# A new layout of projections, logits, shifts and maxima over the steps of a strip in halo attention

### What does this kernel compute?

```python
q = einsum('bchw,oc->bohw', x, q_weight)            # in blocks of 8x8
kv = einsum('bchw,oc->bohw', x, kv_weight)          # padded by 3, in windows of 14x14
attn = einsum('bnqd,bnkd->bnqk', q, k) * SCALE
attn = attn + pos_embed_rel(q, height_rel, width_rel)
attn = softmax(attn, axis=-1)
out = einsum('bnqk,bnkd->bnqd', attn, v)
return x + out                                      # x enters _gn before the projections
```

### What was edited?

`plan` assigns the tasks to other steps. All four query tasks of a strip are now two strips ahead ("Q", 2) and stand in steps 7, 9, 10 and 11, where two of them were in steps 0 and 1 of the strip before theirs. The logits move from steps 2 and 3 to 1 and 2, the first key group from steps 6 and 7 to 0 and 3, the second from 9 and 10 to 5 and 6, the last values from step 5 to 0, the turnings from steps 4 and 11 to 3 and 10. The maxima follow a table instead of a rule, with two blocks in steps 8 and 9. SyncE stores both query groups late in a strip and issues both loads at the head of the next. The same loops over `MAXIMA` stand on VectorE (not shown), and the prologue takes 9 blocks of maxima instead of 8.

```diff
 def plan(t):
     steps = [[] for _ in range(TILES)]
-    steps[0] = [("Q", 1, 1, 0)]
-    steps[1] = [("Q", 1, 1, 1)]
-    steps[2] = [("B", 1, 0, 0), ("B", 1, 0, 1)]
-    steps[3] = [("B", 1, 1, 0), ("B", 1, 1, 1)]
-    steps[4] = [("N", 0, 1), ("V", 1, 0)] + ([("W", 1, 0)] if t == NB - 1 else [])
-    steps[5] = [("V", 0, 3)] + ([("W", 0, 3)] if t == 0 else [])
-    steps[6] = [("K", 2, 0, 0)]
-    steps[7] = [("K", 2, 0, 1)]
-    steps[8] = [("V", 1, 1)] + ([("W", 1, 1)] if t == NB - 1 else []) + ([("Z", 0)] if t == NB - 2 else [])
-    steps[9] = [("K", 2, 1, 0)]
-    steps[10] = [("K", 2, 1, 1)]
-    steps[11] = [("N", 1, 0), ("Q", 2, 0, 0)]
-    steps[12] = [("V", 1, 2)] + ([("W", 1, 2)] if t == NB - 1 else []) + [("Q", 2, 0, 1)] \
-        + ([("Z", 1)] if t == NB - 2 else [])
+    top, edge = t == 0, t == NB - 2
+    low = t == NB - 1
+    steps[0] = [("V", 0, 3)] + ([("W", 0, 3)] if top else []) + [("K", 2, 0, 0)]
+    steps[1] = [("B", 1, 0, 0), ("B", 1, 0, 1)]
+    steps[2] = [("B", 1, 1, 0), ("B", 1, 1, 1)]
+    steps[3] = [("N", 0, 1), ("K", 2, 0, 1)]
+    steps[4] = [("V", 1, 0)] + ([("W", 1, 0)] if low else [])
+    steps[5] = [("K", 2, 1, 0)]
+    steps[6] = [("K", 2, 1, 1)]
+    steps[7] = [("Q", 2, 0, 0)]
+    steps[8] = [("V", 1, 1)] + ([("W", 1, 1)] if low else []) + ([("Z", 0)] if edge else [])
+    steps[9] = [("Q", 2, 0, 1)]
+    steps[10] = [("N", 1, 0), ("Q", 2, 1, 0)]
+    steps[11] = [("Q", 2, 1, 1)]
+    steps[12] = [("V", 1, 2)] + ([("W", 1, 2)] if low else []) + ([("Z", 1)] if edge else [])
     return steps
...
        ("K", 1, 0, 0), ("K", 1, 0, 1), ("K", 1, 1, 0), ("K", 1, 1, 1),
        ("B", 0, 0, 0), ("B", 0, 0, 1), ("B", 0, 1, 0), ("B", 0, 1, 1),
        ("W", 0, 0), ("W", 0, 1), ("W", 0, 2), ("V", 0, 0), ("V", 0, 1), ("V", 0, 2),
-       ("N", 0, 0), ("Q", 1, 0, 0), ("Q", 1, 0, 1)]
+       ("N", 0, 0), ("Q", 1, 0, 0), ("Q", 1, 0, 1), ("Q", 1, 1, 0), ("Q", 1, 1, 1)]
 NPRO = len(PRO)
 PLANS = [plan(t) for t in range(NB)]
 AT = {}
...
-LEAD = 5
-
-
-def max_of(s):
-    if s < NB - 8:
-        return 0, s + 8
-    return (1, s - LEAD) if s >= LEAD else None
+AHEAD = 9
+MAXIMA = {0: [(0, 9)], 1: [(0, 10)], 2: [(0, 11)], 6: [(1, 0)], 7: [(1, 1)], 8: [(1, 2), (1, 3)], 9: [(1, 4), (1, 5)],
+          10: [(1, 6)], 11: [(1, 7)], 12: [(1, 8)]}
 def build(nc, x, wq, wk, wv, relr, masks_c, keyhot_c, bhot_c, ident_c, mean8_c, out):
...
             move_b(0, 0, PROAT["B", 0, 0, 1], 144)
             move_b(0, 1, PROAT["B", 0, 1, 1], 160)
             move_shift(0, 0, PROAT["N", 0, 0], 192)
+            store_q(0, PROAT["Q", 1, 0, 1], 208)
+            store_q(1, PROAT["Q", 1, 1, 1], 224)
             with sp.Fori(0, IMGS) as b:
                 p0 = sp.snap(b * TASKS)
                 s0 = sp.snap(b * (NB * STEPS))
-                n0 = sp.snap(b * (16 * (10 * NB + 2)) + 192)
+                n0 = sp.snap(b * (16 * (10 * NB + 2)) + 224)
                 for t in range(NB):
                     now, nxt = t % 2, (t + 1) % 2
                     n = n0 + 16 * (10 * t + (2 if t == NB - 1 else 0))
-                    store_q(0, p0 + at(t - 1, ("Q", 2, 0, 1)), n + 16)
                     sp.wait_ge(st_done, s0 + (t * STEPS + 1))
                     sp.sem_inc(passed_sp, 1)
                     load_q(nxt, 0)
-                    store_q(1, p0 + at(t, ("Q", 1, 1, 1)), n + 32)
                     load_q(nxt, 1)
-                    move_b(nxt, 0, p0 + at(t, ("B", 1, 0, 1)), n + 48)
-                    move_b(nxt, 1, p0 + at(t, ("B", 1, 1, 1)), n + 64)
-                    move_shift(now, 1, p0 + at(t, ("N", 0, 1)), n + 96)
-                    move_k((t + 2) % NB, 0, p0 + at(t, ("K", 2, 0, 1)), n + 112)
+                    move_b(nxt, 0, p0 + at(t, ("B", 1, 0, 1)), n + 16)
+                    move_b(nxt, 1, p0 + at(t, ("B", 1, 1, 1)), n + 32)
+                    move_shift(now, 1, p0 + at(t, ("N", 0, 1)), n + 64)
+                    move_k((t + 2) % NB, 0, p0 + at(t, ("K", 2, 0, 1)), n + 80)
+                    move_k((t + 2) % NB, 1, p0 + at(t, ("K", 2, 1, 1)), n + 96)
                     if t == NB - 2:
-                        move_z(0, p0 + at(t, ("Z", 0)), n + 128)
+                        move_z(0, p0 + at(t, ("Z", 0)), n + 112)
                         n = n + 16
-                    move_k((t + 2) % NB, 1, p0 + at(t, ("K", 2, 1, 1)), n + 128)
-                    move_shift(nxt, 0, p0 + at(t, ("N", 1, 0)), n + 160)
+                    store_q(0, p0 + at(t, ("Q", 2, 0, 1)), n + 112)
+                    move_shift(nxt, 0, p0 + at(t, ("N", 1, 0)), n + 144)
+                    store_q(1, p0 + at(t, ("Q", 2, 1, 1)), n + 160)
                     if t == NB - 2:
                         move_z(1, p0 + at(t, ("Z", 1)), n + 176)
             for g in range(GROUPS):
...
                         pe.wait_ge(moved_k[g], 2 * MK)
                         pe.wait_ge(moved_b[g], MB)
                     pe.wait_ge(moved_z, 2 * MZ)
-                    for m in range(8):
+                    for m in range(AHEAD):
                         maxima(0, m, 2 * m)
                 if k == 0:
                     pe.wait_ge(xs_ready, 4)
...
                             pe.wait_ge(moved_s, h0 + (2 * t + s // 6 + 1) * MS)
                         for g in range(GROUPS):
                             scores(t, s, g, s0 + (STEPS * t + 2 * s + g))
-                        block_of = max_of(s)
-                        if block_of is not None:
-                            ahead, m = block_of
-                            if ahead and m == 0:
-                                for g in range(GROUPS):
-                                    pe.wait_ge(moved_q[g], q0 + (t + 2) * MQ)
-                                    pe.wait_ge(moved_b[g], b0 + (t + 2) * MB)
-                                    pe.wait_ge(moved_k[g], k0 + (t + 2) * MK)
-                                if t == NB - 1:
-                                    pe.wait_ge(moved_z, z0 + 4 * MZ)
-                            maxima((t + ahead) % NB, m, m0 + (24 * t + 24 * ahead + 2 * m))
+                        for k, (ahead, m) in enumerate(MAXIMA.get(s, [])):
+                            if k == 0:
+                                if ahead and m == 0:
+                                    for g in range(GROUPS):
+                                        pe.wait_ge(moved_b[g], b0 + (t + 2) * MB)
+                                        pe.wait_ge(moved_k[g], k0 + (t + 2) * MK)
+                                    if t == NB - 1:
+                                        pe.wait_ge(moved_z, z0 + 4 * MZ)
+                                maxima((t + ahead) % NB, m, m0 + (24 * t + 24 * ahead + 2 * m))
                         for item in PLANS[t][s]:
                             task(t, item, p0 + at(t, item), at(t, item),
                                  {"x": x0 + (4 + t + (1 if t >= NB - 2 else 0)),
                                   "q": q0 + (t + 2) * MQ,
                                   "m": m0 + (24 * t + (24 if item == ("N", 0, 1) else 36))})
+                        for k, (ahead, m) in enumerate(MAXIMA.get(s, [])):
+                            if k == 1:
+                                maxima((t + ahead) % NB, m, m0 + (24 * t + 24 * ahead + 2 * m))
                         for g in range(GROUPS):
                             if s % 4 == 0 and g == 0:
                                 first = "V" if t else "W"
```

### Where does the old version spend its time?

How to read it: one execution, slowest core, us unless ns; L and a number is a source line. 1 busy time by engine, 2 the same in 40 slices (tenths; PEclk the granted TensorE clock), 3 DMA queues, 4 the chain that set the end, 5 groups by cost and what they waited for, 6 DMA issues and landing times.

```text
span 6640.7 us, 312242 instructions
## 1 busy us (share of the span) xinstructions
PE 5200.5 (78%) x134837; PEld 3948.4 (59%) x134837; DVE 3580.2 (54%) x6371; ACT 2252.0 (34%) x4702; POOL 1805.8 (27%) x1704
## 2 busy tenths in 40 slices
PE   0078888888878888788888888788888888888887
PEld 0056666666666666666666666666666666666665
DVE  5645555555545555555555555555555555455554
ACT  0023333333333333333333333333333333333333
POOL 2212232222222223223232222222232232323232
PEclk9989999898989898888989998898999899898988
DMA  7644444434444444444444444444444443434444
GB/s 266 254 128 127 127 134 132 133 120 134 127 137 123 126 131 134 135 123 137 123 140 120 132 132 126 140 121 138 122 131 136 129 135 120 146 116 136 124 131 129
DMA packets 406404, 905.67 MB, mean 136 GB/s; under 512 B 54197, under 2 KB 262399, under 8 KB 404735
## 3 DMA queue, kind: packets, MB, share of 16 engines
q1 hardware_dynamic: 359103, 652.71, 32.0%
q0 software_dynamic: 45888, 232.32, 11.2%
HBM read 564.44 MB, written 320.41 MB: 133 GB/s over the span
## 4 chain that ended last, share of the span: by engine, by line
PE 44%; DMA 33%; issue 8%; DVE 6%; SPq 5%; ACT 2%; POOL 1%; DVEq 0%; ACTq 0%; POOLq 0%
PE pvb L629 10%; DMA qs<-q_mem 6%; PE proj L521 6%; PE stb L606 6%; PE mxb L594 6%; DMA q_mem<-qnat 5%; DMA k_mem<-knat 5%; DMA b_mem<-qnat 5%; PE proj L551 5%; PE stb L611 5%; DMA bl<-b_mem 4%; PE proj L533 4%; PE proj L503 4%; DMA s_mem<-nmt 3%; DVE vt L826 3%
## 5 line engine op out<-in xcount | busy, mean ns | idle before, releaser
L769 ACT ACTIVATE prob<-stb 128x512 f32<-128x512 f32 (+1 forms) x2496 | 1288.7, 562 | 1699.3 <-PE stb L611 1697.3
L914 DVE TENSOR_REDUCE nm<-mxb 128x2 f32<-128x392 f32 x2320 | 1202.0, 560 | 883.0 <-PE mxb L594 882.1
L459 POOL TENSOR_TENSOR ostage<-osc,ostage 128x256 f32<-128x256 f32 x576 | 421.5, 732 | 3779.3 <-DVE osc L924 3777.2
L629 PE MATMUL pvb<-prob,vt 128*32 128x64 f32 (+1 forms) x27648 | 1156.3, 254 | 92.7 <-issue 90.5
L629 PE MATMUL pvb<-prob,ones 128*32 128x64 f32 (+1 forms) x27648 | 1128.5, 250 | 67.9 <-issue 67.7
L606 PE MATMUL stb<-bl,bhot 66*64 66x512 f16 (+1 forms) x4992 | 998.7, 399 | 232.0 <-DMA bl<-s_mem 206.1
L920 DVE RECIPROCAL rr<-pvb 128x256 f32<-128x256 f32 x576 | 1008.7, 1751 | 211.0 <-PE pvb L629 210.8
L611 PEld LDWEIGHTS stb<-qs,ks 128*64 128x64 f16 x19968 | 871.1, 116 | 313.7 <-issue 118.0
L611 PE MATMUL stb<-qs,ks 128*64 128x128 f16 (+1 forms) x19968 | 988.0, 223 | 74.4 <-issue 74.4
L594 PE MATMUL mxb<-ks,qs 128*64 128x128 f16 x18560 | 765.1, 227 | 253.3 <-DMA bl<-b_mem 217.1
L629 PEld LDWEIGHTS pvb<-prob,vt 128*32 128x32 f32 x27648 | 708.7, 116 | 395.8 <-issue 393.1
(11 more groups left out here) (68 smaller groups left out, 3969.6 us busy)
## 6 DMA issues: line engine op xcount, KB each, us to landing
ks<-k_mem SPq DMA_DIRECT2D x588, 208.0 KB, 3.6
qs<-q_mem SPq DMA_DIRECT2D x582, 192.0 KB, 4.0
k_mem<-knat SPq DMA_DIRECT2D x196, 416.0 KB
ostage<-in_x POOLq DMA_DIRECT2D x98, 768.0 KB, 5.7
q_mem<-qnat SPq DMA_DIRECT2D x194, 384.0 KB
b_mem<-qnat SPq DMA_DIRECT2D x194, 384.0 KB
out_x<-ostage POOLq DMA_DIRECT2D x96, 768.0 KB, 5.3
qs<-in_x SPq DMA_DIRECT2D x64, 768.0 KB, 7.0
```

The source lines that it names most:

```text
L459: nc.gpsimd.tensor_tensor(here, osc[:, w % 2], here, ALU.add).then_inc(res_done, 1)
L629: mm = nc.tensor.matmul(o, v, prob[:, g, h].rearrange("p r q -> p (r q)")[:, c0:c0 + n], start=(blk == m and m % 2 == 0 and g == 0 and kin ...
L769: nc.scalar.activation(prob[:, g, :, r0:r0 + n, :], stb[g][:].rearrange("p (h r q) -> p h r q", h=GH, r=2)[:, :, r0:r0 + n, :], ACT.Exp).t ...
L914: nc.vector.tensor_reduce(nm[:, m // 6, 2 * s:2 * s + 2, m % 6], windows, axis=AX.XY, op=ALU.max, negate=True).then_inc(max_done, 1)
```

### What were the times without the change?

| what | value |
|---|---|
| time, median of 3 runs (lowest to highest) | 6677.8 us (6644.59 to 6688.07) |
| the profiled execution's own time | 6642.24 us |
| its span | 6640.7 us |
| TensorE matmul busy | 5200.5 us (78%) |
| VectorE busy | 3580.2 us (54%) |
| ScalarE busy | 2252.0 us (34%) |
| mean granted TensorE clock (1 is full) | 0.906 |
| the chain that ended last: TensorE, DMA, issue | 44%, 33%, 8% |
| one strip, first scores to first scores (from 3315.07 to 3378.24 us) | 63.17 us |
| one step without logits, scores to scores (from 3357.19 to 3361.09 us) | 3.90 us |

### What was predicted before the run?

TensorE was taken to set the pace, with 628 us of waits behind stores and loads and a lower clock after them. From 6678 us, minus 430 (waits), minus 140 (clock), plus 290 (new wait) gave 6398, stated as 6390 us, range 6120 to 6690.

### Faster or slower?

New time over old: 1.0075, so slower.

The changed kernel takes 6703.41 us (median of 11 runs, 6680.04 to 6720.19) against 6657.6 us for the kernel before on the same chip (11 runs, 6611.24 to 6688.07). The ratio is 1.0075, with an interval of 1.005 to 1.010: 0.75% slower.

A forecast was written before the change was run, and what follows sets the result against it.

The forecast's parts named there:

- The gain: TensorE's waits for logits' rows, shifts and queries, 628 us or 6.5 us a strip: about 4.5 us a strip won, 430 us.
- The split by place: What stays of TensorE's three waits: about 1 us a strip for the queries, 1 us for the second shifts.
- The loss: ScalarE's eviction of the second key group, at step 5, waits for the first group's load: about 3 us a strip, 290 us.
- after overlap with other gaps: Exponentials of step 6 wait while ScalarE waits: about 3 us a strip lost, counted after overlap, 290 us.
- The sum: Whole kernel: 6678 - 430 - 140 + 290 = 6398 us, stated as 6390 us.
- 140 us back from the clock: TensorE runs at a lower clock after gaps; with most gaps gone, perhaps 1.5 us a strip won, 140 us.
- The way to be slower: Transfers collide, ScalarE blocked 8 us instead of 3, 480 us more, clock dropping: about 6900 us; slower had chance 0.21.

### Why the prediction failed

**The cause.** The kernel got 0.75% slower because the eviction of the second key group moved to step 5, where ScalarE must wait for the load of the first group, with the exponentials of step 6 behind it. TensorE stood for them 405.5 us in 96 strips. With nothing changed but that ScalarE waits for the first group's store instead of its load, the changed kernel took 6193.73 us, 0.927 of the kernel before (0.923 to 0.931). The same weaker wait in the old layout was worth 0.3%.

The forecast was 6390 us, between 6120 and 6690, with a chance of 0.13 for a time within 1% of the kernel before; 6703.41 us was measured.

**The gain was forecast right.** About 430 us of the 628 us that TensorE waited for logits' rows, shifts and queries were to go; 447.3 us went. The split by place was off: the queries kept 1.7 us a strip (158.9 us / 96) where 1 us was forecast, the shifts 0.2 us where 1 us was.

**The loss was seen and made too small.** The forecast saw that ScalarE would stand at step 5 for the key load. It put the transfers ahead of the blocked eviction at 16 to 18 us and TensorE's work in that time at 13 us. In the trace after they run from 3308.17 to 3325.93 us, 17.8 us with ScalarE's share, and TensorE has work for 13.5 us of them. The difference is the wait of 4.2 us. The forecast then left 3 us a strip (290 us) "after overlap with other gaps": TensorE has no other gap in that time, and 405.5 us came, 115.5 us more.

**The clock behind the new wait was left out, and that is the step that failed most.** The sum took 140 us back from the clock, as waits of 2 to 3 us at three places went, and charged nothing for the clock behind the wait that it added; a falling clock was named only for the slower outcome. The mean granted clock went from 0.906 to 0.909 only, and TensorE's busy time rose by 59.0 us for nearly the same number of matmuls in the trace (134837 before, 134877 after): 199 us off, the largest miss of the sum. Behind one of the new waits, of 4.2 us, the clock was 0.59 in the mean for 6 us of work. The Trainium skill, "TensorE: Matmul & The Clock Gate", section "Part 1: The HAM clock gate", has the clock at either of two levels by how busy the engine has been; the trace agrees, with 0.50 in the 4 us after the wait and 1.00 from 5 us after it on. With ScalarE held for the store alone, TensorE's new wait was down to 15.9 us and its busy time was 5081.0 us, 119.5 less than before the change. So the 140 us for the waits that went were nearly right, and the new wait cost 178.5 us of busy time on top of its own length. Its price was 405.5 + 178.5 = 584 us, where 290 us was forecast. Taking all but 15.9 us of it away shortened the span by 525.4 us, since some 57 us came back in waits for queries and in gaps marked "issue".

**The sum.** From the two traces: 447.3 us less for the three waits; 403.7 us more for exponentials (1.8 to 405.5); 27.4 us more for maxima on VectorE (1.6 to 29.0); 28.3 us more of gaps marked "issue" (158.2 + 145.9 + 74.4 + 33.7 + 25.8 = 438.0 before, 285.8 + 115.6 + 42.8 + 17.3 + 4.8 = 466.3 after); 59.0 us more busy. That is 71.1 us more, and the spans differ by 77.9 us. The maxima and the gaps, 55.7 us together, had no term in the forecast.

**The way to be slower** that was named, ScalarE blocked 8 us instead of 3 with the clock dropping after it, at about 6900 us, had the right mechanism. ScalarE did wait that long, 746.0 us in 98 waits or 7.6 us each, but TensorE had work for a part of it and lost 4.2 us a strip.

What stays open: the gaps that the profile marks "issue", about 4.9 us a strip after the change, most of them in the logits with their many short matmuls and in the products with the values. No run took them apart.

### What carries over to other kernels?

Before a task is moved to an earlier step, look up on each engine that works in order what it waits for there, and what stands behind it: an eviction that waits for a transfer holds up everything behind it. When a wait is added, price it with the clock behind it, as the waits that go are priced. A staging buffer can be written again when its store has landed; to hold it until the load that follows has landed too cost 0.3% in one layout and 7.6% in another. And moving the task later isn't the same as loosening its wait: with the second key group in steps 7 and 9 instead of 5 and 6 the time fell 1.3% instead of 7.6%, since SyncE's list is served in order and what came late in it came late for the next strip.

### What did the runs show of the hardware that was not expected?

A wait of TensorE in each strip cost more than its length. Taking 389.6 us of waits away shortened the span by 525.4 us, with 178.5 us less busy time at the higher granted clock (0.909 to 0.944). In the old layout, with the second key group one step earlier, 298.2 us of waits for exponentials came with 150.1 us more busy time (5200.5 to 5350.6) at a lower clock (0.906 to 0.881); other waits grew there too, so the 454 us by which the median rose (6669.53 to 7123.77) are not theirs alone.
